# Output product, first norm, routing and sending as a two-round pipeline, and another order of copies in the queries' attention

**Profiler page.** How to read it: one execution, slowest core, us unless ns; L and a number is a source line. 1 busy time by engine, 2 the same in 40 slices (tenths; PEclk the granted TensorE clock), 3 DMA queues, 4 the chain that set the end, 5 groups by cost and what they waited for, 6 DMA issues and landing times. The chain is left out here.

```text
span 1392.3 us, 27669 instructions
## 1 busy us (share of the span) xinstructions
PE 1153.5 (83%) x10966; PEld 815.5 (59%) x10966; DVE 843.7 (61%) x2165; ACT 608.7 (44%) x1837; POOL 254.2 (18%) x287
## 2 busy tenths in 40 slices
PE   6999968799999999999996898849877776784492
PEld 3666544466666666566675887837655454463492
DVE  3665646576766767676775683357776676266125
ACT  2444424354545554554543542235675676230000
POOL 2222203222222212122201000020211111101303
PEclk9999979899999999999997898755999998776696
DMA  5500000000000000000003210012110000750222
GB/s 200 173 0 1 1 1 0 1 1 1 1 1 1 1 1 1 1 1 1 1 2 137 87 64 2 4 49 79 54 49 1 1 2 1 258 201 0 55 76 63
DMA packets 32508, 54.86 MB, mean 39 GB/s; under 512 B 3232, under 2 KB 27293, under 8 KB 31373
## 3 DMA queue, kind: packets, MB, share of 16 engines
q1 hardware_dynamic: 30684, 50.34, 10.7%
q0 software_dynamic: 768, 1.84, 0.4%
q10 hardware_dynamic: 928, 0.92, 0.3%
HBM read 48.50 MB, written 4.59 MB: 38 GB/s over the span
## 5 line engine op out<-in xcount | busy, mean ns | idle before, releaser
L676 POOL TENSOR_TENSOR cross_rms<-cross_rms,minus_half 125x16 f32<-125x16 f32 (+1 forms) x40 | 116.1, 2901 | 379.9 <-DVE cross_rms L849 379.9
L888 PE MATMUL psum<-cross_w_kv,cross_xT 128*125 128x512 f32 x384 | 172.9, 594 | 0.0
L710 ACT ACTIVATE cross_P<-cross_P,cross_row_min 112x487 f32<-112x487 f32 x128 | 88.6, 693 | 108.1 <-DVE cross_row_min L804 107.9
L888 PEld LDWEIGHTS psum<-cross_w_kv,cross_xT 128*125 128x125 f32 x384 | 68.4, 188 | 70.5 <-issue 70.5
L820 DVE TENSOR_TENSOR cross_kn<-cross_kn,cross_rms 125x512 f32<-125x512 f32 (+1 forms) x80 | 51.7, 688 | 79.4 <-POOL cross_rms L676 79.4
L446 PE MATMUL psum<-rope_w_qkv,rope_xT 128*112 128x512 f32 x192 | 89.9, 606 | 0.9 <-ACT rope_xT L334 0.9
L1838 ACT ACTIVATE over_P<-psum,over_minus_max 125x112 f32<-125x112 f32 x256 | 86.8, 376 | 0.0
L908 PEld LDWEIGHTS psum<-cross_kT,cross_qT 64*112 64x112 f32 x1024 | 59.5, 175 | 41.6 <-issue 39.4
L842 DVE COPY cross_kn<-psum 125x512 f32<-125x512 f32 (+1 forms) x80 | 54.3, 688 | 43.0 <-ACT cross_squares L734 43.0
L804 DVE CUSTOM_DVE_ANT_0 cross_P<-psum,cross_mask_bias 112x487 f32<-112x487 f32 x128 | 79.4, 656 | 0.3 <-issue 0.3
L1888 DVE TENSOR_REDUCE over_max<-psum 125x4 f32<-125x448 f32 x96 | 55.1, 616 | 36.7 <-PE psum L2021 36.7
(11 more groups left out here) (326 smaller groups left out, 2422.9 us busy)
## 6 DMA issues: line engine op xcount, KB each, us to landing
moe_w<-in_w SPq DMA_DIRECT2D x10, 1024.0 KB, 12.7
moe_more_w<-in_w SPq DMA_DIRECT2D x6, 1024.0 KB, 13.4
rope_w_qkv<-in_L_attn_w_qkv SPq DMA_DIRECT2D x3, 1024.0 KB, 7.4
cross_ctx<-in_ctx SPq DMA_DIRECT2D x1, 3000.0 KB
over_ctx<-in_ctx SPq DMA_DIRECT2D x1, 3000.0 KB
cross_w_kv<-in_L_xattn_Wkv SPq DMA_DIRECT2D x1, 2048.0 KB
kron_b_up_then_router<-in_B_up SPq DMA_DIRECT2D x1, 2048.0 KB, 9.4
kron_a_up_then_a_down<-in_A_up SPq DMA_DIRECT2D x1, 2048.0 KB, 14.5
```

The costliest lines, as they stand in the source:

```text
L676: pool.tensor_tensor(ssq[0:n, m, 1, :], ssq[0:n, m, 0, :], env.minus_half[0:n, 0:H], ALU.pow).then_inc(s_rms, 1)
L710: act.activation(P[u % 4][:], P[u % 4][:], ACT.Exp, bias=low[:, u:u + 1], scale=-1.0, accum_out=sums[:, u:u + 1]).then_inc(s_exp, 1)
L888: last = pe.matmul(out[0:n, :], turned(m, seq)[:, k, 0:n], w[:, k, j * 512:(j + 1) * 512], start=k == 0, stop=k == KC - 1)
```

**Timings so far.**

| what | us |
| --- | --- |
| median of 3 runs | 1398.18 |
| lowest and highest | 1394.45 to 1407.04 |
| the profiled execution | 1394.17 |
| its span in the trace | 1392.3 |
| TensorE busy | 1153.5 (83%) |
| VectorE busy | 843.7 (61%) |
| ScalarE busy | 608.7 (44%) |
| GpSimd busy | 254.2 (18%) |
| granted clock of TensorE, mean | 0.895 |

**Task.**

```python
def _L1_xattn_ref(query, key, value, ...):          # 16 heads of 16, 375 context rows
    q, k, v = query @ Wq + bq, key @ Wk + bk, value @ Wv + bv        # per head
    attn = jax.nn.softmax(q @ k.T / sqrt(16), axis=2)                # over the queries
    return (attn @ v) @ Wo.T + bo
...
def _L1_ffn_ref(x, ...):
    y1 = _ln(x + _mha(x, in_proj_w, in_proj_b, out_proj_w, out_proj_b), ln1_g, ln1_b)
    y2 = _ln(y1 + _moe(y1, wg, w1, b1, w2, b2), ln2_g, ln2_b)
    return y2
def _moe(x, wg, w1, b1, w2, b2):                    # E = 8 experts, cap = 112 rows each
    gates = jax.nn.softmax(xf @ wg, axis=-1)
    idx = jnp.argmax(gates, axis=-1)
    mask1 = jax.nn.one_hot(idx, E)
    loc = jnp.sum((jnp.cumsum(mask1, 0) - 1.0) * mask1, -1)          # place in the expert's queue
    keep = loc < cap
    slot = jnp.where(keep, idx * cap + loc, E * cap)
    disp = jnp.zeros((E * cap, D)).at[slot].set(xf, mode='drop')
    h = disp @ w1 + b1
    y = h @ w2 + b2
    return jnp.where(keep, gate_val * y[slot], 0.0)
...
x = x + _L1_xattn_ref(_layernorm(x), ctx, ctx, ...)
x = x + _L1_ffn_ref(_layernorm(x), ...)
```

**Patch.** In the queries' attention ScalarE copies the keys of the next sequence ahead of the first two exponentials of tile 2, and the turned rows of the next sequence behind those of tile 0 as before. VectorE copies the outputs of the sequence before, and masks the next queries, in tile 1: the outputs ahead of the sums, the queries behind them. The output product of the attention over sequences moves into the phase of the experts; its bias is added to the stream by GpSimd one phase earlier. There each sequence goes through addition, statistics and norm, with the scaling by the root fused with the shift; the logits of the first six sequences are routed while the last two are still under way, and the scatters of the first round are issued ahead of the second routing. The rows of two experts are read first and those of six in a second transfer. The place in an expert's queue comes from sums of one-hot matrices in PSUM and no longer from running sums on VectorE. In the last norm GpSimd issues gathers with the powers in three groups, and VectorE finishes the first four sequences after the seventh one's statistics.

```diff
@@ phase_cross_attention_queries, scalar
                 for c in range(NT):
+                    if c == 2 and n < B:
+                        keep_kT(n)
                     exponential(b, c, 0)
                     exponential(b, c, 1)
-                    if n < B:
-                        if c == 0:
-                            keep_xT(n)
-                            keep_cT01(n)
-                        if c == 2:
-                            keep_kT(n)
+                    if c == 0 and n < B:
+                        keep_xT(n)
+                        keep_cT01(n)
                     exponential(b, c, 2)
                     exponential(b, c, 3)
@@ phase_cross_attention_queries, vector
                     shift(b, c, 3)
-                    if n < B and c == 2:
-                        mask_queries(n)
+                    if c == 1 and b >= 1:
+                        keep_oT(b - 1)
                     if step(b, c) >= 1:
                         sums(*divmod(step(b, c) - 1, NT))
+                    if c == 1 and n < B:
+                        mask_queries(n)
                     if c == 1 and n + 1 < B:
                         normalise(n + 1)
-                    if c == 1 and b >= 1:
-                        keep_oT(b - 1)
+                    if c == 2 and n < B:
+                        add_bias(n)
                     if c == 2 and b >= 1:
                         add(b - 1)
-                    if c == 2 and n < B:
-                        add_bias(n)
@@ phase_attention_over_sequences
-            rstd_by_sequence(pool, env, mv, s_var, s_rstd)
+            pool.wait_ge(ahead.loaded, ahead.all)
+            for b in range(B):
+                ring.wait_read(pool, ("xT", b), 0)
+                pool.tensor_tensor(env.y[:, b, :], env.y[:, b, :], bo[:], ALU.add)
...
-            add_and_normalise(dve, env, (add_bias, add, added), stats, mv, z, g1, b1, s_stats, s_var, s_rstd,
-                              s_z, s_g, s_y)
...
-            ring.wait_read(pe, ("oT", BL - 1), 0)
-            for b in range(B):
-                out = ring.wait_free(pe, ("out", b), 0)
-                for k in range(KC):
-                    last = pe.matmul(out[0:T, 0:D], oT[:, k, b, :], wo[:, k, :], start=k == 0, stop=k == KC - 1)
-                last.then_inc(ring.full(("out", b)), 1)
@@ phase_capacity_experts
+        ROUNDS = [range(0, 6), range(6, B)]
+        ROWS = [range(0, 2), range(2, E)]
+        names = [("out", b) for b in range(B)]
+        names += [("yT", 0), ("yT", 1), ("logits", 0)] + [("yT", b) for b in range(2, 6)]
+        names += [("yT", 6), ("loc", 0), ("loc", 1), ("logits", 1), ("yT", 7)]
...
@@ gpsimd
+            for b in range(B - 1):
+                inverse_roots(b, b + 1)
+            scatter(0)
+            scatter(1)
+            inverse_roots(B - 1, B)
+            for b in range(2, B):
+                scatter(b)
             for b in range(B):
                 pool.tensor_tensor(env.x[:, b, :], env.x[:, b, :], be2[:], ALU.add)
             pool.wait_ge(stored, 16 * E)
...
-            for b in range(3):
+            for b in range(B):
+                if b >= 3:
+                    pool.wait_ge(s_res, B + b - 2)
                 gather(b)
-            for b in range(B):
-                if b + 3 < B:
-                    pool.wait_ge(s_res, B + b + 1)
-                    gather(b + 3)
-                pool.wait_ge(s_var, B + b + 1)
-                pool.tensor_tensor(mv[:, b, 3:4], mv[:, b, 2:3], env.minus_half[0:T, 0:1], ALU.pow)\
-                    .then_inc(s_rstd, 1)
+                if b == 6:
+                    inverse_roots(B, B + 4)
+            inverse_roots(B + 4, B + 7)
+            inverse_roots(B + 7, B + 8)
@@ scalar
-            for i in range(2):
-                act.dma_start(rows[:, 4 * i:4 * i + 4, :],
-                              env.slots[4 * i * CAP:4 * (i + 1) * CAP, :].rearrange("(e p) d -> p e d", p=CAP))\
-                    .then_inc(s_rows_in, 16)
+            for i, group in enumerate(ROWS):
+                lo, hi = group[0], group[-1] + 1
+                act.dma_start(rows[:, lo:hi, :], env.slots[lo * CAP:hi * CAP, :].rearrange("(e p) d -> p e d", p=CAP))\
+                    .then_inc(s_rows_in[i], 16)
@@ vector
+            def statistics(n, y, gamma, to):
+                dve.wait_ge(s_res, n + 1)
+                dve.bn_stats(stats[:, n, :], y).then_inc(s_stats, 1)
+                dve.wait_ge(s_stats, 2 * n + 1)
+                dve.bn_aggr(mv[:, n, 0:2], stats[:, n, :]).then_inc(s_stats, 1)
+                dve.wait_ge(s_stats, 2 * n + 2)
+                dve.tensor_scalar(mv[:, n, 2:3], mv[:, n, 1:2], EPS, None, ALU.add).then_inc(s_var, 1)
+                dve.scalar_tensor_tensor(to, y, mv[:, n, 0:1], gamma, ALU.subtract, ALU.mult).then_inc(s_z, 1)
+
+            def scaled(n, out, src, shift):
+                dve.wait_ge(s_rstd, n + 1)
+                dve.wait_ge(s_z, n + 1)
+                return dve.scalar_tensor_tensor(out, src, mv[:, n, 3:4], shift, ALU.mult, ALU.add)
...
+            for b in range(B):
+                add_attention(b)
+                if b >= 1:
+                    finish_first(b - 1)
+                statistics(b, env.y[:, b, :], g1[:], z[b % 2][:])
+                if b == 6:
+                    route(0)
+            finish_first(B - 1)
+            route(1)
...
+            for b in range(B):
+                add_expert(b)
+                statistics(B + b, env.y[:, b, :], g2[:], rows[:, b, :])
+                if b == 6:
+                    for c in range(4):
+                        finish(c)
+            for c in range(4, B):
+                finish(c)
@@ tensor
+            for b in range(B):
+                acc = ring.wait_free(pe, ("out", b), 0)
+                for k in range(KC):
+                    last = pe.matmul(acc[0:T, 0:D], oT[:, k, b, :], wo[:, k, :], start=k == 0, stop=k == KC - 1)
+                last.then_inc(ring.full(("out", b)), 1)
...
+            turn_y(0)
+            for b in range(1, 6):
+                turn_y(b)
+                logits(b - 1)
+            logits(5)
+            acc = ring.wait_free(pe, ("loc", 0), 0)
+            pe.wait_ge(s_hot, 1)
+            pe.matmul(acc[0:T, 0:6 * E], earlier[:], hot[:, 0:6, :].rearrange("p b e -> p (b e)"),
+                      start=True, stop=False)
+            for d in range(1, 6):
+                last = pe.matmul(acc[0:T, d * E:6 * E], ones[:], hot[:, 0:6 - d, :].rearrange("p b e -> p (b e)"),
+                                 start=False, stop=d == 5)
+            last.then_inc(ring.full(("loc", 0)), 1)
...
             def turn_rows(e):
                 acc = ring.wait_free(pe, ("dT", e), 0)
-                pe.wait_ge(s_rows_in, 32)
+                pe.wait_ge(s_rows_in[0 if e in ROWS[0] else 1], 16)
                 transposes(pe, env, acc, rows[:, e, :], CAP, 128, KC).then_inc(ring.full(("dT", e)), 1)
```

More of the change, by code:

```diff
@@ L2102, in phase_attention_over_sequences @@
         NH, DH, BL = 4, 64, T * B // 128
-        win, wo, bv, bo, g1, b1, own = (ahead[n] for n in ("w_in", "w_out", "b_v", "b_out", "ln_gamma", "ln_beta",
-                                                            "block_bias"))
+        win, bv, bo, own = (ahead[n] for n in ("w_in", "b_v", "b_out", "block_bias"))
         xT = sb("xT", [128, KC, T, B])
@@ L2132, in phase_attention_over_sequences @@
             names += [("O", u - 3)] * (0 <= u - 3 < BL) + [("oT", u - 4)] * (u >= 4)
-        names += [("out", b) for b in range(B)]
         ring = Ring(env, names)
@@ L2279, in _ @@
                     transposes(pe, env, out, o[w % 2], 128, 128, KC).then_inc(ring.full(("oT", w)), 1)
-            ring.wait_read(pe, ("oT", BL - 1), 0)
-            for b in range(B):
-                out = ring.wait_free(pe, ("out", b), 0)
-                for k in range(KC):
-                    last = pe.matmul(out[0:T, 0:D], oT[:, k, b, :], wo[:, k, :], start=k == 0, stop=k == KC - 1)
-                last.then_inc(ring.full(("out", b)), 1)
-        ring.close(1)
[L2289 to L2325, removed]
-    for b in range(B):
-        pool.wait_ge(s_var, b + 1)
-        pool.tensor_tensor(mv[:, b, 3:4], mv[:, b, 2:3], env.minus_half[0:T, 0:1], ALU.pow).then_inc(s_rstd, 1)
+        ring.close(1)
 def expert_weights(w1, w2, experts):
@@ L2340, in expert_weights, with capacity_experts_ahead @@
     return items, signals
-def capacity_experts_ahead(nc, ctx, w_gate, w1, w2, b2, ln_g, ln_b, own_row, iota8, before):
+def capacity_experts_ahead(nc, ctx, w_gate, w1, w2, b2, ln_g, ln_b, token, iota8, before):
     E, CAP = 8, B * T // 8
@@ L2374, in phase_capacity_experts @@
         w_in = [where[i].apart[f"w1_{i}"] for i in range(WB)]
+        wo, g1, be1 = (mha[n] for n in ("w_out", "ln_gamma", "ln_beta"))
         wg, b2_sb, g2, be2 = (ahead[n] for n in ("w_gate", "b2", "ln_gamma", "ln_beta"))
-        own_row, io, earlier = (ahead[n] for n in ("own_row", "iota8", "earlier"))
```

(175 more changed lines are left out.)

61 lines of the change are left out of this document (11 added, 50 removed).

**After the run.**

| | before | changed |
| --- | --- | --- |
| median, us | 1402.61 (4 runs) | 1353.21 (4 runs) |
| lowest to highest, us | 1394.45 to 1410.72 | 1350.33 to 1357.57 |
| span of the profiled execution, us | 1392.3 | 1355.8 |

The account below looks back on a forecast made before the run. No engine is saturated in the queries' attention, where TensorE waits for copies; the last stage is serial. Gains of 20 + 14 + 2 + 1.5, about 38 us of 1398, gave 1360 us, range 1342 to 1380.

Parts of the forecast that it names:

- The values' matmuls wait for the mask because they reuse its bank: Queries' attention: TensorE waits for VectorE to mask the queries before the values' matmuls, 18.1 us over seven sequences.
- Up to 27.7 us, I count 20: Queries' attention: earlier copies remove waits for mask (18.1 us) and last outputs (9.6 us); 20 us counted as gain.
- the discount: Queries' attention: VectorE and ScalarE are about 70% busy, so some of 27.7 us returns as waits for scores; 20 counted.
- 14 us forecast: Last stage, serial from output product to sending: pipelined, the last scatter starts near 1284.5 instead of 1298.79, 14 us less.
- The pitch of 2.1 us a sequence: Last stage: the pipeline needs about 2.1 us a sequence, as the same operations do in the last norm.
- 22.4 forecast: Last stage: output product begins at 1250.60; after routing the first round, nearly 5 us, its scatters begin at 1273.
- the second round did wait for the root behind two scatters: Last stage: the last sequence's root waits behind two first-round scatters, then the second routing ends near 1282.
- 33.9 forecast: Last stage: output product begins at 1250.60, and the last scatter starts near 1284.5.
- Reading two experts' rows first: Experts' phase: reading only two experts' rows first should cut about 2 us from the 5.01 us read.
- Sending the gathers together: Last norm: sending the gathers together and finishing in batches gives about 1.5 us.
- The feared other side: Queries' attention: VectorE stalls in tile 1, stage grows 20 us against 17 gained behind, time 1401 us; within 1% given 0.06.

**Why the prediction was right, and where its sum was off.**

**The main cause.** The kernel fell from 1402.6 to 1353.2 us, ratio 0.9651, for two reasons that add up. With the new order of copies alone the ratio was 0.9775; with the new last stage alone it was 0.9876; their product is 0.9654. In the queries' attention, which became 22.9 us shorter, TensorE no longer waits for VectorE's masking of the queries (18.1 us over seven sequences, now none) and waits less for the copy of the outputs (9.6, now 4.6), because both are done in the second of the three tiles (tile 1), the outputs first, and so release their PSUM banks before TensorE wants them or soon after; its matmuls there are also busy 7.7 us less, at a higher granted clock. In the last stage the time from the output product to the last scatter fell from 48.2 to 34.1 us.

**"The values' matmuls wait for the mask because they reuse its bank": right.** In the changed kernel, putting the mask alone back behind the maxima of tile 2 brought back a wait of 18.1 us and made the stretch from the first scores to the last 156.7 us instead of 137.7. The forecast had it come straight behind the maxima of tile 1; it comes behind the sums there, and that was early enough.

**"Up to 27.7 us, I count 20": right in size, incomplete in kind.** The waits for the mask and the outputs did shrink by 23.1 us, and the scores' wait for exponentials took 7.6 of that back (10.0 to 17.6), as the discount supposed. That leaves 15.5; all of TensorE's idle time between the first and the last scores shrank by 16.6. The term that was missing from the sum is TensorE's clock: the same matmuls were busy 107.4 us at a granted clock of 0.95 instead of 115.1 at 0.91, 7.7 us more gain, and the two make the 24.3 us measured. So the forecast of 20 came close partly by luck: less waiting went away than was counted, and a term that the forecast had not priced made up for it. That term is not steady: with the old order of copies and the new last stage TensorE was idle as long as before (46.5 us against 46.9) but busy 120.5 us instead of 115.1. The link is a tendency. In three traces with the old place of the mask, 18 groups of twelve value matmuls came behind a wait of 2.75 to 2.77 us: nine took 4.2 to 5.5 us, nine 2.9. In three traces with the whole new order, the 21 such groups came behind no wait and all took 2.8 to 2.9 us. What decides between the nine and the nine was not settled. The Trainium skill, "TensorE: Matmul & The Clock Gate", Part 1, says that the clock has two levels, 1.2 and 2.4 GHz, and that how busy TensorE has lately been decides between them; the traces agree as to the levels: over one group of 4.54 us the granted clock was 0.62, mostly the lower level, and over one of 2.75 us it was 1.00, the upper one.

**The three moves are one move.** The forecast simply added the two waits, of the mask and of the outputs. But undone singly the moves cost 19.0 us (mask), 6.5 (the keys' copy on ScalarE) and 23.7 (the outputs' copy) between first and last scores, 49.2 in all, while undoing all three cost 24.3 us in one pair of traces and 29.3 in another. With the outputs' copy behind the sums, the mask and the normalisation, TensorE waited 18.3 us for it instead of 4.6, and the keys' matmuls behind it mostly ran in 4.0 to 5.3 us instead of 2.8: 161.4 us, no better than the 162.0 before. Moving the mask forward therefore pays only where the outputs' copy stands ahead of it. The keys' copy mattered through the bank that the last four of the value matmuls reuse (8.4 us of waits when it came late), not through the exponentials; its 6.5 us rest on one trace. A fourth, smaller move, the addition of the values' bias ahead of that of the finished outputs in tile 2, was not undone by itself, so its share stays open.

**The last stage: right, 14 us forecast and 14.1 measured.** The pitch of 2.1 us a sequence was 2.17, the first scatter began 23.3 us behind the start of the output product (22.4 forecast), the second round did wait for the root behind two scatters, and the last scatter began 34.1 us behind it (33.9 forecast). Agreement this close is partly luck: three other executions of the same last stage took 33.4 us. The forecast did not say which part of the pipeline pays. With one routing of all eight sequences behind the norm, that time was 36.7 us, 11.5 less than before. Of these, 7.5 come from turning the rows and computing the logits inside the norm, 4.5 from the norm's own shorter course (pitch 2.17 for 2.70); the routing itself, with the places in the experts' queues now taken from matmuls, took 1.2 us longer (6.1 us against 4.9), a cost that the forecast did not have. The two rounds give 2.6 us more (3.3 against the executions of 33.4).

**The read and the tail.** Reading two experts' rows first was counted at 2 us; the read took 2.68 us instead of 5.01. Sending the gathers together was counted at 1.5 us and gave 0.7: GpSimd's gathers wait for VectorE, whose pitch is 1.65 us a sequence, and the end is still a chain of additions, statistics, one root and the last scalings.

**38 forecast, 36.5 in the traces, 49 in the medians.** In the two traces everything from the queries' attention on is 40.1 us shorter, and the untouched code ahead of it 3.6 us longer: 36.5. By stages the forecast of 38 was thus met within about 2 us. The medians are 49 us apart, with an interval from 39 to 59, which holds the 40.1 near its lower end. The profiled execution of before (1394.17 us) lies 8.4 us under its kernel's median and that of the changed kernel (1357.57) 4.4 us over its own. Where the other executions differ from these two was not traced, so no stage can be named for the remaining 9 us. Untouched code can supply as much: the stage ahead of the queries' attention took from 67.4 us (granted clock 0.79) to 81.7 us (0.59) in the eight traces, and seven later executions of the kernel before had a median of 1395.35 us instead of 1402.61. Whether the new order also quickens the clock in stages behind it was not settled.

**The feared other side**, VectorE stalling in tile 1 on the queries' product, did not come about: VectorE waited once for a queries' product (1.5 us, for the first sequence) and once for the outputs (3.0 us, for the last); between them the copy, the sums and the mask never waited for TensorE.

**What to carry to other kernels.**

Where PSUM banks go round in a fixed order, look for the reader that frees the bank of the next producer, and put the reads in the order in which the banks are wanted; move all of them, since one left behind can take the whole gain back (161.4 us against 137.7). A removed wait of TensorE can be worth more than its length where matmuls behind it run at the lower clock: here 16.6 us less idle time brought 7.7 us of faster matmuls along. Look at all groups behind such a wait and not at one: here half of them were slow. Before a stage is split into rounds, price the pipeline without the split: here it had 11.5 of the 14.1 us.

**What the runs showed of the hardware.**

The granted clock of untouched code differs from run to run of closely related kernels. The scaled self-attention with its 560 matmuls took (stretch, length, busy us of the engines, granted clock third from the end), with the last stage alone changed:

```profile
930.20:997.60 67.40, 54.11 (x560) 39.74 (x560) 53.26 (x123) 40.11 (x88) 7.50 (x10) 0.79 0.18 60
```

and with the outputs' copy put back:

```profile
929.20:1010.90 81.70, 70.94 (x560) 52.02 (x560) 54.38 (x122) 40.69 (x88) 7.43 (x9) 0.59 0.16 52
```

That is 14.3 us, 1% of the kernel, and more than several of the effects studied here. TensorE's busy time grew by 16.8 us, so part of it filled idle time. VectorE's busy time differs by 1.1 us. Stages had to be compared by themselves, not kernels by their totals.
